# Attention: the fourth value product ahead of all four turns of the next input

## The edit

In the plan, the fourth value product moves from behind the second turn of x to ahead of the first. `PRODUCED` and `NORM`, whose entries were hung on (XT, 0), now hang on (PV, 3), which stands at the same place in the plan. In steps with XT the first exponential hangs on (XT, 0) and the first sum on (XT, 1); steps without keep them at (PV, 3). `SCORES` is not edited, so in the first attention the second score product moves with (PV, 3), and in both attentions so does VectorE's second softmax shift.

```diff
     FULL_STEP = [(QT, 0), (QT, 1), (TURN, 0), (TURN, 1), (QT, 2), (TURN, 2), (TURN, 3), (PV, 0),
                  (QT, 3), (TURN, 4), (TURN, 5), (PV, 1), (TURN, 6), (TURN, 7), (PV, 2),
-                 (XT, 0), (XT, 1), (PV, 3), (XT, 2), (XT, 3), (OUT, 0), (OUT, 1), (OUT, 2), (OUT, 3)]
+                 (PV, 3), (XT, 0), (XT, 1), (XT, 2), (XT, 3), (OUT, 0), (OUT, 1), (OUT, 2), (OUT, 3)]
...
-    PRODUCED = {(TURN, 6): 0, (XT, 0): 1, (OUT, 0): 2, (OUT, 1): 3}
+    PRODUCED = {(TURN, 6): 0, (PV, 3): 1, (OUT, 0): 2, (OUT, 1): 3}
     SCORES = {(PV, 2): 0, (PV, 3): 1, (OUT, 0): 2, (OUT, 2): 3}
-    EXPONENT = {(PV, 3): 0, (OUT, 0): 1, (OUT, 2): 2}
-    SUM = {(PV, 3): 0, (OUT, 0): 1, (OUT, 2): 2}
+    EXPONENT = {(XT, 0): 0, (OUT, 0): 1, (OUT, 2): 2}
+    SUM = {(XT, 1): 0, (OUT, 0): 1, (OUT, 2): 2}
+    NO_XT_EXPONENT = NO_XT_SUM = {(PV, 3): 0, (OUT, 0): 1, (OUT, 2): 2}
     STATS = {(QT, 0): 0, (QT, 1): 1, (TURN, 1): 2, (QT, 2): 3}
-    NORM = {(TURN, 6): 0, (TURN, 7): 1, (PV, 2): 2, (XT, 0): 3}
+    NORM = {(TURN, 6): 0, (TURN, 7): 1, (PV, 2): 2, (PV, 3): 3}
...
         def step(s):
+            exponents = EXPONENT if s.has_w else NO_XT_EXPONENT
             for k, (kind, a) in enumerate(s.plan):
-                if s.has_v and (kind, a) in EXPONENT:
-                    exponent(s.u + 1, 1 - s.par, EXPONENT[kind, a])
+                if s.has_v and (kind, a) in exponents:
+                    exponent(s.u + 1, 1 - s.par, exponents[kind, a])
...
             v_par, hi = 1 - s.par, s.hi
+            sums = SUM if s.has_w else NO_XT_SUM
...
-                if s.has_v and (kind, a) in SUM:
-                    softmax_sum(s.u + 1, v_par, SUM[kind, a])
+                if s.has_v and (kind, a) in sums:
+                    softmax_sum(s.u + 1, v_par, sums[kind, a])
```

## What the kernel has to compute

```python
q = (layernorm(x) @ Wq + bq)            # 4096 x 512, heads of 32
k, v = ctx @ Wk + bk, ctx @ Wv + bv     # 64 rows for each batch
scores = einsum('bhtk,bhsk->bhts', q, k) * scale   # the first attention is causal over the 64 keys
weights = softmax(scores, axis=-1)
out = einsum('bhts,bhsk->bhtk', weights, v)
x = x + tanh(g) * (out.transpose(0, 2, 1, 3).reshape(B, T, H * Dh) @ Wo + bo)
```

## Where the time went without the edit

| what | before |
|---|---|
| median of three runs | 2366.42 us (2364.7 to 2366.81) |
| the profiled execution | 2367.54 us, span 2365.6 us |
| TensorE busy | 2167.8 us, 92% |
| VectorE busy | 1098.2 us, 46% |
| ScalarE busy | 907.2 us, 38% |
| GpSimd busy | 916.8 us, 39% |
| 100 to 332 us (first attention) | TensorE 217.92, VectorE 191.31, ScalarE 105.13 us busy |
| 2106 to 2350 us (second attention) | TensorE 217.94, VectorE 200.03, ScalarE 108.05 us busy |

### Profiler output for the unedited kernel

How to read it: one execution, slowest core, us unless ns; L and a number is a source line. 1 busy time by engine, 2 the same in 40 slices (tenths; PEclk the granted TensorE clock), 3 DMA queues, 4 the chain that set the end, 5 groups by cost and what they waited for, 6 DMA issues and landing times.

```text
span 2365.6 us, 28809 instructions
## 1 busy us (share of the span) xinstructions
PE 2167.8 (92%) x10308; PEld 1805.3 (76%) x10308; DVE 1098.2 (46%) x1695; ACT 907.2 (38%) x1341; POOL 916.8 (39%) x761
## 2 busy tenths in 40 slices
PE   4799998899999999999899999999999985799995
PEld 3688887688888888887677878778778874678774
DVE  4687886432322332331323222322332245789885
ACT  3444443332222232222344444444444443354442
POOL 1222122510000000006366566576565571377685
PEclk8899999999999999999999999999999997899998
DMA  7122141420210110202244244344343443112212
GB/s 256 55 80 77 58 154 42 160 90 1 71 59 12 71 45 26 71 29 79 94 127 154 94 142 146 93 151 129 106 155 112 125 139 97 54 59 81 93 40 71
DMA packets 112708, 218.74 MB, mean 92 GB/s; under 512 B 36457, under 2 KB 36986, under 8 KB 112381
## 3 DMA queue, kind: packets, MB, share of 16 engines
q1 hardware_dynamic: 103452, 191.03, 24.9%
q0 software_dynamic: 9184, 26.76, 3.3%
HBM read 177.88 MB, written 39.88 MB: 92 GB/s over the span
## 4 chain that ended last, share of the span: by engine, by line
PE 70%; DVE 10%; POOL 6%; issue 5%; ACT 3%; DMA 3%; SPq 0%; POOLq 0%; DVEq 0%; ACTq 0%
PE bank L118 13%; PE bank L119 13%; PE bank L120 13%; PE pair L120 9%; PE pair L118 9%; PE pair L119 9%; DVE ml_h L1283 3%; POOL a_prob L470 1%; POOL order L1069 1%; POOL a_normed L505 1%; PE bank L818 1%; DMA ml_stage<-w_all 1%; ACT x_tiles L549 1%; DVE a_top L644 1%; PE pair L1321 1%
## 5 line engine op out<-in xcount | busy, mean ns | idle before, releaser
L1283 DVE TENSOR_TENSOR ml_h<-ml_hidden,ml_h 128x512 fp32r<-128x512 f32 (+1 forms) x272 | 258.4, 951 | 997.2 <-ACT ml_h L1165 994.4
L1165 ACT ACTIVATE ml_hidden<-pair,ml_b 128x512 f32<-128x512 f32 (+1 forms) x272 | 184.0, 677 | 894.9 <-PE pair L120 890.7
L118 PE MATMUL bank<-ml_w,ml_h 128*128 128x512 f32 x1056 | 422.2, 400 | 43.7 <-DVE ml_h L1283 43.7
L118 PE MATMUL pair<-xt,ml_w 128*128 128x512 f32 (+1 forms) x1088 | 417.3, 384 | 0.0
L120 PE MATMUL pair<-xt,ml_w 128*128 128x512 f32 (+1 forms) x1088 | 417.2, 383 | 0.0
L119 PE MATMUL pair<-xt,ml_w 128*128 128x512 f32 (+1 forms) x1088 | 417.1, 383 | 0.0
L119 PE MATMUL bank<-ml_w,ml_h 128*128 128x512 f32 x1056 | 416.9, 395 | 0.0
L120 PE MATMUL bank<-ml_w,ml_h 128*128 128x512 f32 x1056 | 416.7, 395 | 0.0
L1062 POOL TENSOR_TENSOR ml_w<-ml_stage,ml_w 128x1024 fp32r<-128x1024 f32 x160 | 385.2, 2408 | 0.0
L118 PEld LDWEIGHTS bank<-ml_w,ml_h 128*128 128x128 f32 x1056 | 201.5, 191 | 91.8 <-DVE ml_h L1283 50.7
L118 PEld LDWEIGHTS pair<-xt,ml_w 128*128 128x128 f32 x1088 | 205.3, 189 | 40.7
(11 more groups left out here) (171 smaller groups left out, 3396.0 us busy)
## 6 DMA issues: line engine op xcount, KB each, us to landing
ml_stage<-w_all SPq DMA_DIRECT2D x160, 512.5 KB, 3.6
x_tiles<-x SPq DMA_DIRECT2D x24, 1024.0 KB, 5.8
a_res<-x SPq DMA_DIRECT2D x16, 1024.0 KB, 7.8
ml_other<-w_all SPq DMA_DIRECT2D x32, 256.5 KB, 5.8
ml_res<-x SPq DMA_DIRECT2D x8, 1024.0 KB, 5.6
x1s<-ml_res SPq DMA_DIRECT2D x8, 1024.0 KB, 4.3
x<-a_res SPq DMA_DIRECT2D x7, 1024.0 KB, 4.4
out<-a_res SPq DMA_DIRECT2D x7, 1024.0 KB, 4.5
```

The source lines that it names most:

```text
L118: pe.matmul(out, w[0], x[1], start=start, stop=False)
L1165: last = act.activation(dst, hid_bank[j % 2][:, 0:n], ACT.Relu, bias=b1[:, j:j + 1])
L1283: dve.tensor_tensor(h_hl[:, j % 2, 1, 0:n], hidden[:, j % 2, 0:n], h_hl[:, j % 2, 0, 0:n].bitcast(F32), ALU.subtract).then_inc(hid_ready, 1)
```

## Expected

TensorE and VectorE were taken to set the pace together; 0.6 to 0.75 us lost in each of seven first-attention and six second-attention steps, 8 to 10 us in all, gave 2375 us, range 2367 to 2381.

## Measured

New time over old: 1.0104, so slower.

The changed kernel takes 2390.79 us (median of five, 2388.22 to 2392.01), the kernel before 2365.23 us beside it. The ratio is 1.0104, 95% interval 1.009 to 1.0118: 1% slower, some 25 us, where 10 us were forecast (2375 us, at most 2381). The direction was right, the size was 2.5 times too small.

What follows compares the result with a forecast made beforehand.

Steps and rivals of the forecast that it cites:

- the wait ahead of the first turn goes: Before the next input's first transpose: TensorE's wait, 1.48 us in the first attention, 2.23 in the second, filled by the value product.
- the fourth turn would be held by the ring of four banks, released in order: Ahead of XT 3: it takes PV 3's bank, so waits for VectorE's remainder behind the second shift, until about 166.9.
- a step loses 0.6 to 0.75 us, 8 to 10 us in all: Seven steps of the first attention, six of the second: output projection starts near 168.9 against 168.2, 2221.8 against 2221.07.
- the sum: Output projection's start: PV 3's remainder until 166.9, then XT 3 0.5 us and third scores 1.4 us, near 168.9.
- two waits of 2.5 us in sum: TensorE between third value product and output projection: its two waits of 2.5 us become waits of about 3.3 us.
- the delay is handed on: VectorE's first residual additions follow the outputs closely and its list is as long as before, so the step's delay passes on.
- The strongest way to the other side: Remainders early enough for XT 3 in most steps: some 0.8 us a step kept, ending near 2356 us; chance of faster 0.12.

## Looking back

### Why the prediction was right in direction and wrong in size

**What sets the measured loss.** The changed kernel is 1.04% slower, about 25 us. In its steps the fourth turn of the next input takes over the bank of the fourth value product, and VectorE empties that bank only behind a 2.4 us softmax shift. TensorE therefore waits up to 2.33 us ahead of the fourth turn, in many steps after a wait of 0.67 us and 0.7 us of work. Over eleven of the thirteen steps concerned these waits cost about 6 us. The larger part, about 19 us, comes after them: in ten of the eleven the granted clock falls to its lower level (0.51 of full speed from 166 to 173 us, 1.2 of 2.4 GHz), and output products start 0.43 us apart in place of 0.23. With the waits filled by repeated transposes, and nothing else changed, the clock stayed at 1.00 over the eleven steps and the kernel took 2367.9 us in place of 2390.8. With VectorE's remainder put ahead of the shift it took 2357.7 us.

**That the wait ahead of the first turn goes: right in the first attention, half right in the second.** The value product filled the 1.48 us of the first. Of the 2.23 us of the second some 1.1 us stayed, now ahead of the value product, which has to wait for the remainder of the last turned probabilities. The forecast also had no wait ahead of the third turn, where 0.67 us appeared.

**That the fourth turn would be held by the ring of four banks, released in order: right, with its times.** VectorE was to take the remainder until about 166.9 us, in a step that started 0.24 us later in the new trace; the turn began at 167.15. That is one kind of step of the first attention; in the other kind, which takes turns with it, the wait was 1.96 us. Two kernels confirm the cause from different sides: the remainder moved ahead of the shift (2357.7 us), and the value product moved by one place, so that the turn takes a bank that is emptied earlier (2360.6 us).

**That a step loses 0.6 to 0.75 us, 8 to 10 us in all: right for the waits, but taken for the whole.** Counted from the start of the step's first shift, the first output product came at 8.66 us before the change (168.20 less 159.54), at 9.31 with the waits filled (167.66 less 158.35) and at 10.84 in the changed kernel (170.62 less 159.78). So the ring costs 0.65 us, and the slow products 1.53 us more by the start of the output alone. Over whole steps the ring costs about 0.6 us in either attention (247.03 us with the waits filled against 243.51 before over six steps, 217.71 against 214.91 over five), at the lower end of the forecast.

**The step that failed** is the sum: it had no term for TensorE's clock, and that term is about 19 of the 25 us. It priced the third scores at 1.4 us and everything behind them at the speed of the trace before. Scores that had taken 1.4 us took 2.7 (167.92 to 170.62), and a few output products more were slow. The forecast had "two waits of 2.5 us in sum" become 3.3 (in the step of the first attention that it was worked out for they became 3.0) and saw only 0.8 us in that. It did not ask what the waits' new size and place do to the clock. In the first attention TensorE had waited 1.48 us, worked for about 6 us, in every other step waited 0.97 us, and the granted clock had stayed at 1.00 over six steps; after the change 0.67 and 2.33 us stood 0.7 us apart, or one wait of 1.96 us stood ahead of the fourth turn, and the clock fell in all six. In the second it fell in four of five steps, and in two of five before. The Trainium skill, in "TensorE: Matmul & The Clock Gate", section "A second HAM failure mode: psum-queue depth-cycling", tells of a kernel that cycles through the banks of PSUM and is idle for short times between groups of matmuls, often enough for the clock to go back and forth between its two levels. The trace agrees, with ten falls in eleven steps and 0.95 granted over them, against two falls and 1.00 and 0.98 before the change.

**That the delay is handed on: right, and more than thought.** In the same step the slow outputs held VectorE as well, which idled 1.40 us ahead of its first residual addition, where before the change it had run on.

**The strongest way to the other side** was that the remainders come early enough for the fourth turn, with about 2356 us. It did not happen in the changed kernel, but it is what came of putting VectorE's remainder ahead of the shift: 2357.7 us.

**Where expectations of the experiments missed.** The kernel with filled waits was expected at about 2375 us, from 9 us of waiting and 16 of clock. It took 2367.9: by the eleven steps compared it is about 6 and 19, and the stretch between the attentions was 4.3 us shorter in its trace, which neither explains. With the remainder in the middle of the shift 2363 us were expected and 2357.7 measured. With the value product one place later the clock was to stay up; it did in the first attention and fell in two of five steps of the second.

### What to carry to other kernels

In a ring of buffers that are released in order, moving one use changes whose release the uses behind it wait for: write down for each use the one that it takes its buffer from (here four places back), and what the releasing engine does just before it. Keep long side work of that engine behind a release that the fast engine needs, or in its middle. And price a new wait of TensorE twice, once for itself and once for the products behind it at the lower clock: here the second was about three times the first.

### What the runs showed of the hardware that was not expected

- With the remainder in the middle of the shift, waits of 0.67 and 1.07 us close together (0.70 us alone in every other step) left the granted clock of the first attention at 0.99, with one fall in six steps. In the changed kernel 0.67 and 2.33 us (1.96 us alone in every other step) brought it to its lower level in all six.
- The same waits do not always do it: the changed kernel has one step, in the second attention, with 0.39 us ahead of the third turn and 2.33 us ahead of the fourth, and the clock stayed at 1.00.
- One fall cost the changed kernel 1.5 us or more: the step from 281.96 to 324.08 us lasted 42.12 us, and the same step with the waits filled by transposes 40.55. In the kernel before, two steps of the second attention had a fall and took 43.08 and 43.16 us, and three without one 42.88 to 42.91: there a fall cost only about 0.2 us.
- Transposes through the identity kept the clock up. All that was added to fill the waits was such transposes (12 and 16 in a row in place of 8 and 4), and the granted clock was 1.00 in both attentions.
- How long the lower clock lasts was not the same from step to step. With the same two waits (0.67 and 2.33 us) it lasted nearly 7 us in one step of the changed kernel (0.66 granted over 165 to 175 us) and less than 4 in another (0.83 over 336 to 346). Why was not tried.
